# Reordering the ends, row sums and tiles of a recurrence and feed-forward kernel on eight cores

### What does this kernel compute?

```
def cond(x, h0, Wx, Wh, b):                   # x: (128, 32, 128)
    xw = x @ Wx + b
    h[t] = tanh(xw[:, t] + h[t-1] @ Wh)       # 32 steps, one after the other
def ffn(h):                                   # act_qdq: scale from the largest |value| of all, 16 bits
    h    = act_qdq(h)
    up   = act_qdq(h @ deq4(w_up).T)
    gate = act_qdq(h @ deq4(w_gate).T)
    sig  = fixed_qdq_u16(sigmoid(gate))
    gate = act_qdq(gate * sig)
    o    = act_qdq(gate * up)
    return o @ deq4(w_down).T
out = x + ffn(cond(x, cond_1024, Wx, Wh, b))
```

### What does the change do?

- "Magnitudes" of the first gate third get their own buffer (before, it was that of `x_grid_part`), and ACT makes them in steps 9 and 10 as well as after them. ACT handles the six gate tiles of step 10 between the sigmoids after the step.
- In steps 1, 3, 4, 9 and 10 DVE sums the last 2 or 3 rows of X by one reduction (`fold_last_x`); before, ACT sums them row by row. In step 0 ACT sums its rows ahead of the next unit's grid copies.
- The second byte pass of ACT (`make_x_odd(t + 1, 1)`) is placed behind the last slots of side work.
- In step 0 `weight_parts(H)` is placed ahead of the first prefix sum. `unbias_tokens` is placed at the start of step 4.
- The last tile of each tile step is made in the next step's slot 0, on PE and ACT.
- In `feed_forward` ACT makes the magnitudes of the second gate third, between the first own steps, and the scaled integers of the own gate. DVE makes the own gate * sig ahead of the last reduction over `sig`, and `gs_up` waits for the up tiles after its first operation.

```diff
@@ -84,6 +84,7 @@
         TILE_STEPS = -(-TILES // TILES_PER_STEP)
         PEAK_STEP = FIRST_TILE_STEP + TILE_STEPS
         GATE_STEPS = (PEAK_STEP, PEAK_STEP + 1, PEAK_STEP + 2)
+        EARLY_MAGNITUDES = (range(0, 5), range(5, 6), range(6, NCH))
         TOKEN_PARTS = 4
         SIDE_BANKS = 2
         half_step = -(-PLAIN_PER_STEP // 2)
@@ -164,7 +165,7 @@
         h_first = sb("h_first", [P, OWN])
         h_split = sb("h_split", [P, 2, OWN], F32R)
         diag = [[sb(f"x_diag{i}", [P, G, OWN, K], F32R) for i in range(2)], [sb("h_diag", [P, G, OWN, K], F32R)]]
-        grid_part = [shared["x_grid_part"], sb("h_grid_part", [P, OWN, P])]
+        grid_part = [sb("x_grid_part", [P, OWN, P]), sb("h_grid_part", [P, OWN, P])]
         keep = sb("keep", [P, OWN // 2, P])
         links = [shared["x_links"][:, :].rearrange("p (n a) -> p n a", a=CHAIN), sb("h_links", [P, OWN, CHAIN])]
         sums = [sb("x_sums", [P, OWN]), sb("h_sums", [P, OWN])]
@@ -285,6 +286,7 @@
         HALVES = ((0, 1), (2, 3))
 
         ROWS_BESIDE_GRID = (0, 0, 1, 2, 4)
+        VECTOR_ROWS = {1: 2, 3: 3, 4: 2, 9: 3, 10: 2}
         X_ORDER = ((1, HALVES[0]), (0, HALVES[1]), (1, HALVES[1]))
         PARTS = 2
         def row_parts(n):
@@ -450,8 +452,10 @@
                     for n in gates_in_slot(t, slot):
                         gate_tile(n)
                 else:
-                    for i in in_slot(slot, step_tiles(t)):
+                    for i in in_slot(slot, step_tiles(t) - 1):
                         tile(t, i)
+                if slot == 0 and step_tiles(t - 1):
+                    tile(t - 1, step_tiles(t - 1) - 1)
 
             pe.wait_ge(ones_set, 1)
             pe.wait_ge(biases_ready, 2)
@@ -603,11 +607,17 @@
                     if slot == 5:
                         bias_tokens()
                 elif t in GATE_STEPS:
-                    for n in gates_in_slot(t, slot):
-                        gate_tile(n)
+                    if slot == 0 and GATE_STEPS.index(t):
+                        for n in EARLY_MAGNITUDES[GATE_STEPS.index(t) - 1]:
+                            early_magnitude(n)
+                    if t < EXACT - 1:
+                        for n in gates_in_slot(t, slot):
+                            gate_tile(n)
                 else:
-                    for i in in_slot(slot, step_tiles(t)):
+                    for i in in_slot(slot, step_tiles(t) - 1):
                         tile(t, i)
+                if slot == 0 and step_tiles(t - 1):
+                    tile(t - 1, step_tiles(t - 1) - 1)
 
             def early_sigmoid(n):
 
@@ -617,7 +627,10 @@
                 nc.scalar.activation(shared["sig"][0][:, s], gate[:, s], ACT.Sigmoid, scale=scale[:, GATE:GATE + 1]) \
                     .then_inc(early_sigmoids, 1)
 
-                act.wait_ge(prefix_ready[X], PARTS * EXACT)
+            def early_magnitude(n):
+
+                act.wait_ge(gate_copied, n + 1)
+                s = slice(n * CH, (n + 1) * CH)
                 nc.scalar.activation(shared["gate_abs"][:, s], gate[:, s], ACT.Abs).then_inc(early_magnitudes, 1)
 
             act.wait_ge(units_set, 2)
@@ -660,6 +673,7 @@
                     negate(H, t, i)
                 if t == 0:
                     make_x_odd(0, 1)
+                    fold_x(0, OWN // 2, OWN)
                 if more_x:
                     for g in HALVES[0]:
                         x_grid(t + 1, g)
@@ -667,19 +681,28 @@
                     fold_x(t, ROWS_BESIDE_GRID[-1], OWN // 2)
                 slot = GRID_SLOT + 1
                 side_work(t, slot)
-                fold_x(t, OWN // 2, OWN)
+                if t:
+                    fold_x(t, OWN // 2, OWN - VECTOR_ROWS.get(t, 0))
                 for part, half in X_ORDER:
                     for g in half:
                         slot += 1
                         side_work(t, slot)
                         if more_x:
                             (x_low if part else x_grid)(t + 1, g)
-                    if more_x and part:
-                        make_x_odd(t + 1, HALVES.index(half))
+                    if more_x and part and half == HALVES[0]:
+                        make_x_odd(t + 1, 0)
                 for slot in range(slot + 1, SLOTS_PER_STEP):
                     side_work(t, slot)
-            for n in range(NCH):
-                early_sigmoid(n)
+                if more_x:
+                    make_x_odd(t + 1, 1)
+                if t == EXACT - 1:
+                    late_gates = [n for slot in range(SLOTS_PER_STEP) for n in gates_in_slot(t, slot)]
+                    for n in range(NCH):
+                        early_sigmoid(n)
+                        if n < len(late_gates):
+                            gate_tile(late_gates[n])
+                    for n in EARLY_MAGNITUDES[2]:
+                        early_magnitude(n)
 
         @block.vector
         def _(dve):
@@ -781,6 +804,13 @@
                 v.tensor_reduce(sums[X][:, first_rows], links[X][:, first_rows, 0:CHAIN - 1], AX.X, ALU.add) \
                     .then_inc(x_rows_summed, OWN // 2)
 
+            def fold_last_x(u, n):
+
+                dve.wait_ge(x_made_odd, PARTS * (u + 1))
+                dve.wait_ge(negated[X], PARTS * (u + 1))
+                v.tensor_reduce(sums[X][:, OWN - n:OWN], links[X][:, OWN - n:OWN, 0:CHAIN - 1], AX.X, ALU.add) \
+                    .then_inc(x_rows_summed, n)
+
             def add_bias(u):
                 dve.wait_ge(x_rows_summed, OWN * (u + 1))
                 v.tensor_scalar(xw[:, u, :], sums[X][:, :], b_col[:, 0:1], None, ALU.add).then_inc(xw_ready, 1)
@@ -952,8 +982,6 @@
                     state_peak(2 * t - 2)
                     if t == PLAIN_STEPS:
                         state_peak(2 * t - 1)
-                elif t == FIRST_TILE_STEP:
-                    unbias_tokens(range(TOKEN_PARTS))
                 elif step_tiles(t - 1):
                     tile_peak(t - 1, 0)
 
@@ -991,15 +1019,17 @@
             spread(v, X, 0, f(x_piece[:, :, 0, late_rows]), late_rows).then_inc(x_first_diag, 1)
             whole_weights(H)
             for t in range(EXACT):
+                if t == FIRST_TILE_STEP:
+                    unbias_tokens(range(TOKEN_PARTS))
                 if t:
                     prefix_sums(X, t, 0)
                 dve.wait_ge(quarters_ready, t + 1)
                 spread(v, H, t, h_quarters[:, :, first_rows], first_rows).then_inc(h_diag_ready, 1)
                 spread(v, H, t, h_quarters[:, :, late_rows], late_rows).then_inc(h_late_diag_ready, 1)
                 if t == 0:
+                    weight_parts(H)
                     dve.wait_ge(keep_ready, 1)
                     prefix_sums(X, 0, 0)
-                    weight_parts(H)
                 prefix_sums(X, t, 1)
                 if t == 0:
                     input_pieces(slice(1, EXACT))
@@ -1017,6 +1047,8 @@
                 if t == PEAK_STEP:
                     scale_products()
                 weights_side(t)
+                if t in VECTOR_ROWS:
+                    fold_last_x(t, VECTOR_ROWS[t])
                 add_bias(t)
                 dve.wait_ge(xw_ready, t + 1)
                 after(folded)
@@ -1033,6 +1065,7 @@
     OWN_STEPS = T - EXACT
     TILES = M * NCH
     SIGMOID_STEPS = (M - 1) * NCH // 2
+    MAGNITUDE_STEPS = NCH // 2
     with ExitStack() as ctx:
         def sb(name, shape, dt=F32):
             return ctx.enter_context(nc.sbuf_tensor(name, shape, dt))
@@ -1066,10 +1099,11 @@
         own_z, own_state = sem("own_z"), sem("own_state")
         up_y, up_copied = sem("up_y"), sem("up_copied")
         own_y, own_y_copied = sem("own_y"), sem("own_y_copied")
-        sig_ready = sem("sig_ready")
+        sig_ready, magnitude_ready = sem("sig_ready"), sem("magnitude_ready")
         own_tokens_ready = sem("own_tokens_ready")
         own_integers = {k: sem(f"own_{k}_integers") for k in ("gate", "up")}
         own_sig, own_o = sem("own_sig"), sem("own_o")
+        own_products, own_gs_integers = sem("own_gs_products"), sem("own_gs_integers")
         down_ready, summed, stored = sem("down_ready"), sem("summed"), sem("stored")
         v_op = sem("v_op")
 
@@ -1154,6 +1188,10 @@
                 nc.scalar.activation(sig[m][:, s], gate[:, m, s], ACT.Sigmoid, scale=scale[:, GATE:GATE + 1]) \
                     .then_inc(sig_ready, 1)
 
+            def magnitude(n):
+                m, s = chunk(n)
+                nc.scalar.activation(gate_abs[m][:, s], gate[:, m, s], ACT.Abs).then_inc(magnitude_ready, 1)
+
             def upper(n):
                 m, s = chunk(n)
                 act.wait_ge(up_y, n + 1)
@@ -1178,6 +1216,9 @@
                 if i < SIGMOID_STEPS:
                     sigmoid(NCH + 2 * i)
                     sigmoid(NCH + 2 * i + 1)
+                    if i < MAGNITUDE_STEPS:
+                        magnitude(NCH + 2 * i)
+                        magnitude(NCH + 2 * i + 1)
                 else:
```

(34 more changed lines are left out.)

### What does the profiler show before the change?

How to read it: one execution, slowest core, us unless ns; L and a number is a source line. 1 busy time by engine, 2 the same in 40 slices (tenths; PEclk the granted TensorE clock), 3 DMA queues, 4 the chain that set the end, 5 groups by cost and what they waited for, 6 DMA issues and landing times. The chain is left out here.

```text
span 481.2 us, 4559 instructions; the slowest of 8 cores (477.4 to 481.2 us)
## 1 busy us (share of the span) xinstructions
PE 317.8 (66%) x1417; PEld 231.0 (48%) x1417; DVE 428.5 (89%) x661; ACT 385.3 (80%) x765; POOL 76.7 (16%) x47
## 2 busy tenths in 40 slices
PE   2937775775853856956947956948838913689904
PEld 2836664665642643643633643744624701455404
DVE  8998798899998997599999899999979776699995
ACT  6677588598799597898997898998797987766930
POOL 0152130140113160140140140140110110000000
PEclk9986795885986597987986987976977976679965
DMA  7300000000000000000000000000000000000000
GB/s 200 137 1 1 0 1 0 0 2 1 1 0 0 0 2 1 0 0 1 1 0 0 2 0 1 1 1 0 1 1 1 1 0 0 22 0 1 0 0 22
DMA packets 2041, 4.86 MB, mean 10 GB/s; under 512 B 480, under 2 KB 1120, under 8 KB 1888
## 3 DMA queue, kind: packets, MB, share of 16 engines
q1 hardware_dynamic: 2016, 4.56, 3.3%
HBM read 4.30 MB, written 0.26 MB: 9 GB/s over the span
## 5 line engine op out<-in xcount | busy, mean ns | idle before, releaser
L552 ACT ACTIVATE x_links<-x_links 128x383 f32<-128x383 f32 x168 | 85.9, 542 | 0.0
L341 POOL TENSOR_SCALAR x_links<-x_links 128x1016 f32<-128x1016 f32 x22 | 37.5, 1704 | 292.8 <-DVE x_links L765 194.2
L775 DVE TENSOR_REDUCE h_sums<-h_links 128x8 f32<-128x3064 f32 x22 | 72.5, 3338 | 0.9 <-ACT h_links L539 0.9
L431 PE MATMUL side<-hs_all,wT 128*128 128x512 f32 x96 | 53.7, 680 | 28.3 <-ACT gate L585 26.6
L385 PE MATMUL x_prod<-x_diag,st_hh 128*128 128x256 f32 x88 | 40.0, 454 | 22.9 <-ACT x_grid_part L519 22.8
L765 DVE TENSOR_TENSOR_SCAN x_links<-keep,x_grid_part 128x1024 f32<-128x1024 f32 x22 | 50.3, 2286 | 0.2 <-ACT x_grid_part L519 0.2
L765 DVE TENSOR_TENSOR_SCAN h_links<-keep,h_grid_part 128x1024 f32<-128x1024 f32 x22 | 49.0, 2272 | 0.2
L526 ACT COPY x_links<-x_prod 128x512 f32<-128x512 f32 x44 | 37.6, 863 | 11.8 <-PE x_prod L385 11.0
L532 ACT ACTIVATE x_links<-x_links 128x512 int8<-128x512 uint8 x22 | 42.7, 1942 | 0.7
L371 PE MATMUL x_prod<-ones,bias_in 128*128 128x512 f32 x44 | 26.2, 594 | 23.2 <-DVE st_all L746 8.7
L585 ACT ACTIVATE gate<-side,scale 128x512 f32<-128x512 f32 x48 | 33.1, 707 | 10.0 <-PE side L431 9.7
(11 more groups left out here) (191 smaller groups left out, 934.0 us busy)
## 6 DMA issues: line engine op xcount, KB each, us to landing
hs_all<-in_xT_all SPq DMA_DIRECT2D x1, 2048.0 KB, 12.2
gate<-in_w_ffn SPq DMA_DIRECT2D x1, 576.0 KB, 13.2
gate<-in_x_rep SPq DMA_DIRECT2D x1, 352.0 KB, 3.5
gate<-in_wx_rep SPq DMA_DIRECT2D x1, 256.0 KB, 4.3
gate<-in_wh_rep SPq DMA_DIRECT2D x1, 256.0 KB, 5.1
xT_own<-in_xT_own SPq DMA_DIRECT2D x1, 256.0 KB, 13.4
x_own<-in_x_own SPq DMA_DIRECT2D x1, 256.0 KB, 2.7
out<-x_own SPq DMA_DIRECT2D x2, 128.0 KB, 1.7
```

The source lines that it names most:

```text
L341: nc.gpsimd.tensor_scalar(minus_slots(c)[:, rows, 0:P - 1], prefix_slots(c)[:, rows, 0:P - 1], -1.0, 1.0, ALU.mult, ALU.mult).then_inc(neg ...
L431: nc.tensor.matmul(side[n % SIDE_BANKS][:, :], wT[:, j, m, :], token_chunk(c), start=True, stop=True).then_inc(y_ready, 1)
L552: nc.scalar.activation(row, row, ACT.Copy, accum_out=sums[X][:, n:n + 1]).then_inc(x_rows_summed, 1)
L775: return v.tensor_reduce(sums[H][:, rows], links[H][:, rows, 0:CHAIN - 1], AX.X, ALU.add)
```

### How long did it take before?

| what | value |
|---|---|
| median of 3 runs | 484.81 us (484.31 to 485.09) |
| the profiled execution's own time | 482.99 us |
| its span (slowest core; the cores take 477.4 to 481.2) | 481.2 us |
| DVE busy | 428.5 us (89%) |
| ACT busy | 385.3 us (80%) |
| PE busy | 317.8 us (66%) |
| POOL busy | 76.7 us (16%) |

### Did it help?

Change in run time: -3.8%.

The changed kernel takes 466.85 us (median of four executions, 465.06 to 480.22) beside 484.95 us for the kernel before. The ratio is 0.9619, 95% interval 0.9579 to 0.9659, which is a gain of 18.5 us (16.5 to 20.4) on 484.81. One execution of each kernel is left out of the ratio, 480.22 us of the changed one, in which the cores of one die had a mean clock of 0.71 to 0.74, and 495.30 us of the one before; without them the medians are 466.37 and 484.81 us.

A forecast was written before the change was run, and what follows sets the result against it. DVE was taken to set the pace, with ACT deciding when it may go on through row sums or quarters held behind ACT's work. Terms summed to about 15 us, 12.5 kept: 472.3 us, range 466.5 to 478.5.

The forecast's parts named there:

- The first turns: Steps 1 and 2: quarters come about 1.9 us sooner behind the moved byte pass; with the rows of step 1, 4.5 us.
- The rows on DVE: Steps 3, 9 and 10: a row costs ACT about 0.5 us, DVE about 0.4 us paid from waits; together 3 us gained.
- The tile steps: In tile steps one ACT tile fewer stands ahead of the quarters, estimated at 0.8 us each: 3 us gained.
- The unbiasing: Step 4: 2.48 us of DVE now ahead of the quarters; state chain slips 2.5 us, two rows return 1: 1.5 us lost.
- The tail: End of first block: earlier magnitudes and gates between sigmoids cut DVE's 8.31 us wait to about 2.5 us: 6 us gained.
- The second block: DVE drops about 5.5 us, but ACT receives about 3 us before its own sigmoid; nearly all given back, so counted nothing.
- The discount: Whole kernel: the sum of about 15 us was cut to 12.5 because ACT and DVE become tighter together.

### Why was the prediction right in its direction and short in its size?

The forecast was 472.3 us, with 466.5 to 478.5 as the range. The median of 466.85 us lies at its very edge, and the ratio of 0.9619 puts the changed kernel at 466.3 us, just below the range. The forecast gain was 12.5 us and the measured one 18.5.

**Main cause.** The kernel became faster because less of ACT's work stands ahead of what DVE waits for: some of it was placed later or into an idle gap of ACT, and some row sums went to DVE. On the slowest core, DVE's waits for the state's quarters (the pieces of the state that PE makes for the next step), for ACT's row sums of X and at the start of the second block fell from 37.5 us together to 13.3. Undone one at a time, and read at the start of the second block (median over the eight cores), the parts are worth: rows of X summed on DVE 7.7 us, tail of the first block 6.4, byte pass (ACT's second `make_x_odd` of a step, 1.93 us) behind the plain steps 4.0, rows of step 0 ahead of the grid copies 2.4, last tile in the next step 2.7 within the tile steps. The place of the unbiasing costs 1.2 us. These make 22.0 us, the whole change moved that point by 19.6 us.

The surplus fits step 4. There the rows on DVE are worth 2.4 us with the unbiasing in its new place, and the unbiasing in its old place makes the step 2.2 us longer with the rows on DVE, but both together changed the step by only 1.9 us. In the kernel before, the unbiasing was stretched to 7.28 us on six of the eight cores, and on these DVE never waited for the rows of step 4; on the other two it waited 2.1 and 2.2 us. So the two parts cover for each other there. This is read from the waits; no run undid both.

**The first turns, forecast 4.5 us, measured 8.3 us: this step failed.** I counted the byte pass and the rows of step 1, and put moving the rows of step 0 at nothing, without a reason. In the kernel before, ACT stood idle for 2.97 us in step 0, waiting for PE's next grid, and the rows now run in that gap. With only those rows put back, `xw` of step 0 (the bias added to the sums of X, ahead of `tanh`) started 2.0 us later, and all later steps stayed later. Of the 8.3 us that stand at `xw` of step 2, the byte pass is worth 3.3 us, the rows of step 0 2.3 us, the two together another 1.2 us, and the rows on DVE 1.3 us. That leaves 0.2 us for the weights' new place in step 0, which no run undid alone.

**The rows on DVE, forecast 3 us in steps 3, 9 and 10, sized too small too.** Between before and after these three steps gave 1.2, 1.6 and 1.2 us, 4.0 us in sum. With all rows back on ACT the kernel lost 7.7 us at the second block, 4.2 of them in these three steps. The forecast had DVE's own reduction paid from its waits, and yet counted only 3 us for eight rows of 0.5 us. The runs gave the whole 4 us: DVE's reduction ran in time that it would have waited anyway, so that a row is worth all of its 0.506 us on ACT. Another 1.4 us, in step 4 with the unbiasing in its new place, is the chance of what DVE had running when POOL began its long product in step 3.

**The tile steps, forecast 3 us, measured 2.7 us.** The quarters stood behind one ACT tile fewer, and the tile in the next step's first slot cost little: with the tile in its own step again, DVE's waits for the quarters rose from 8.3 to 11.7 us on the slowest core.

**The unbiasing, forecast 1.5 us lost in step 4 with its rows counted: the size is near by luck, its path was wrong on six of eight cores.** The forecast was a slip of 2.5 us less 1 us for the rows. Steps 4 and 5 together lost 1.2 us, and with the unbiasing alone put back the kernel reached the second block 1.2 us earlier. I had read 2.48 us for it from one core. On six of the eight cores of the kernel before it took 7.28 us, beside POOL. So step 4 did not become longer by 2.5 us but shorter by 1.9, and step 5, longer by 3.4, took it back: the quarters of step 5 wait for ACT and PE, not for DVE. The forecast slip shows only where nothing was stretched: with the unbiasing alone put back, the two such cores took 33.4 and 34.0 us for step 4, and the changed kernel takes 35.9.

**The tail, forecast 6 us, measured 6.0 us.** From `xw` of step 10 to the second block it is 12.3 us instead of 18.3. The wait of 8.31 us fell to 2.60, with 2.5 forecast. The magnitudes taken into step 9 were nearly free: undoing them moved `xw` of step 9 by 0.2 us only.

**The second block, forecast 0, measured 1.0 us longer (median of the cores, 68.3 to 69.3).** The new order of its work did not make this: with the whole old second block put back it takes 69.3 us as well, and the kernel's time is the same within its interval. That DVE's 5.5 us would be given back to ACT was right: ACT's own sigmoid starts 47.5 us behind the start of the block instead of 43.8 (core 7), and DVE now waits 2.23 us for it and 1.41 us for ACT's quantised own states. A wait for ACT's `up_abs` was there before as well, 2.5 us on three of the eight cores; now it is on all eight, 0.7 to 3.9 us. What I left out is that the block differs from core to core: cores with 66.4 us and with 70.5 us ran the same code in the same execution, at different granted clocks. What decides this stays open.

**The discount.** The terms added up to about 15 us, and I kept 12.5 because I expected ACT and DVE to become tighter together. The sum was too small by about 4.6 us before the second block, so that the discount widened the miss by 2.5.

### What carries over to other kernels?

Where one engine's list feeds two customers, look for its idle gaps and for work in front of them that nobody waits for yet; moving that work into the gap gains time, here 2.0 of 2.97 us, though the engines' busy times hardly move. Work moved to an engine that waits at just that place costs next to nothing there, so count the whole price on the engine that it leaves. Before pricing an operation from a trace, read it on all cores, and judge a stage by the median over the cores beside the slowest. Two parts undone one at a time can add up to more than both are worth together, so undo them together as well where they meet in one step.

### What did the runs show of the hardware that I had not expected?

Some DVE operations stretch beside POOL operations, until these end: the profile shows a longer busy time and no wait. In the changed kernel POOL's product runs from 142.10 to 146.08 us, and DVE's scan over two SBUF inputs, issued meanwhile, ends 1.1 us after that. Its usual time is 1.26 us. The reduction ahead of the scan, with one input, also overlaps the product and takes its usual 1.26 us. Timeline of DVE, then of POOL, changed kernel:

```profile
142.65 1.26 DVE L867 TENSOR_REDUCE addend<-terms 128x96 f32<-128x672 f32 x2
143.95 3.24 DVE L872 TENSOR_TENSOR_SCAN fma<-factor,addend 128x528 f32<-128x528 f32 x1
```

```profile
142.10 3.98 POOL L265 TENSOR_TENSOR x_diag<-mask,x_piece 128x2048 fp32r<-128x2048 f32 x1 [6.76 <-issue]
```

The Trainium skill, page "SBUF — State Buffer", section "SBUF: two separate sides", says that DVE and GpSimd share one pair of ports as an exclusive lock, which a DVE operation with two SBUF inputs (only against a GpSimd operation that reads SBUF), or one in a two-port mode, takes for its whole length, while the other side is fully blocked. POOL's product reads SBUF. By that rule the trace agrees: the scan ends 1.1 us behind POOL's end, and the one-input reduction keeps its 1.26 us. The tensor_scalar operations of the unbiasing stretched from 2.48 to 7.28 us beside POOL's 1.93 and 4.11 us, or held POOL's first one up from 1.93 to 3.79 us; that agrees if they ran in a two-port mode, which no row names.

It was also unexpected that the same second block, in one execution, took 66.4 to 70.5 us on the eight cores. The granted clock from 392 to 424 us differs between them (mean 0.68 to 0.79), but cores 1 and 3 had 0.73 both and took 66.5 and 69.0 us. Whether the clock makes the difference, and what decides which cores stay at 1.2 GHz longer, was not tried.
